# A three-layer graph network: deeper rings, shared PSUM banks, longer pipelines, and layer three's weights applied in stage two

**Profile.** One profiled execution on the slowest core, in us unless ns is written; L12 is line 12 of the kernel. 1 busy time (PEld: TensorE's weight loads), 2 busy tenths in 40 slices (PEclk: granted clock), 3 DMA queues, 4 the chain that ended last, 5 costly groups with the idle time before them and its releaser, 6 DMA issues. The chain is left out here.

```text
span 2746.6 us, 51338 instructions
## 1 busy us (share of the span) xinstructions
PE 1918.0 (70%) x12372; PEld 1702.1 (62%) x12372; DVE 2000.9 (73%) x8287; ACT 1398.6 (51%) x3735; POOL 1844.6 (67%) x1800
## 2 busy tenths in 40 slices
PE   0003888778886777777777999999994556656655
PEld 0002777677775666666666888888884555555555
DVE  8988555555554555555557999999995778888777
ACT  4794333333332222222223666666666777777766
POOL 1105777777776777777767777777755666676664
PEclk9999999999998999999998999999996888888788
DMA  6684777777775777777776888888884666666665
GB/s 215 234 308 154 227 217 219 220 219 220 220 212 169 215 214 228 217 222 220 216 214 201 260 260 261 259 258 264 251 241 132 159 159 159 164 167 167 157 157 137
DMA packets 600968, 576.10 MB, mean 210 GB/s; under 512 B 83395, under 2 KB 561301, under 8 KB 600640
## 3 DMA queue, kind: packets, MB, share of 16 engines
q1 hardware_dynamic: 402272, 337.58, 40.8%
q0 software_dynamic: 57280, 105.90, 17.2%
q10 hardware_dynamic: 141120, 129.32, 13.7%
HBM read 378.74 MB, written 207.75 MB: 214 GB/s over the span
## 5 line engine op out<-in xcount | busy, mean ns | idle before, releaser
L619 POOL DMA_INDIRECT rows<-tab,idx x1323 | 1381.2, 1044 | 532.4 <-issue 376.9
L834 PE MATMUL bank<-mask,rows 128*128 128x128 f32 (+1 forms) x3528 | 666.9, 327 | 312.1 <-DMA rows<-tab,idx 284.7
L834 PEld LDWEIGHTS bank<-mask,rows 128*128 128x128 f32 x3528 | 559.4, 200 | 397.6 <-issue 286.8
L1235 DVE TENSOR_TENSOR sage<-bank,sage 128x256 f32<-128x256 f32 x588 | 247.7, 421 | 534.1 <-PE bank L834 529.6
L619 POOL DMA_INDIRECT rows<-tab_c,idx x441 | 443.5, 1006 | 238.3 <-issue 125.2
L707 ACT ACTIVATE sage<-bank,b_col 128x256 f32<-128x256 f32 x392 | 185.8, 474 | 723.2 <-PE bank L860 718.9
L1215 DVE TENSOR_SCALAR mask<-iota,dcol 128x256 f32<-128x256 f32 (+1 forms) x1323 | 417.6, 349 | 0.1
L935 PE MATMUL bank<-ident,mask 128*128 128x128 f32 x784 | 157.7, 335 | 273.2 <-ACT mask L767 273.1
L935 PEld LDWEIGHTS bank<-ident,mask 128*128 128x128 f32 x784 | 104.8, 168 | 298.9 <-ACT mask L767 287.7
L767 ACT ACTIVATE mask<-cut_w,rows 128x256 f32<-128x256 bf16 (+1 forms) x441 | 186.1, 474 | 188.6 <-issue 112.2
L945 PE MATMUL bank<-rows,sage 128*128 128x131 f32 x1568 | 259.7, 321 | 1.7 <-ACT sage L787 1.6
(11 more groups left out here) (210 smaller groups left out, 3299.2 us busy)
## 6 DMA issues: line engine op xcount, KB each, us to landing
sage<-inv_d SPq DMA_DIRECT2D x588, 128.0 KB
turned<-sage ACTq DMA_DIRECT2D x392, 128.0 KB
tab<-sage ACTq DMA_DIRECT2D x392, 128.0 KB
sage<-turned SPq DMA_DIRECT2D x392, 128.0 KB
tab_c<-sage ACTq DMA_DIRECT2D x196, 132.0 KB
own_w<-tab_c SPq DMA_DIRECT2D x196, 132.0 KB, 2.3
tab<-sage SPq DMA_DIRECT2D x49, 512.0 KB, 3.4
xin<-tab SPq DMA_DIRECT2D x196, 128.0 KB
```

Of the source, the lines that this page charges most:

```text
L619: eng.indirect_dma_start(out=rows[:, s.win[w], 0:width], out_offset=None, in_=table, in_offset=bass.IndirectOffsetOnAxis(ap=idx[:, s.w + w ...
L834: m = eng.matmul(to[:, a:b], rows[:, s.win[w], 0:D], mask[:, s.mw[w], c:c + b - a], start=(w == 1), stop=(w == 2))
L1235: eng.tensor_tensor(agg_t[:, o.r, :], ps[:, 0:TILE], own_t[:, o.v, :], ALU.add).then_inc(S["sum_v"], 1)
```

**Old kernel.**

- time, median of 3 runs: 2742.31 us (2738.61 to 2745.36)
- profiled execution: its own time, its span: 2748.35 us, 2746.6 us
- granted TensorE clock, mean: 0.925
- busy share of PE, DVE, ACT, POOL: 70%, 73%, 51%, 67%
- PE, DVE, POOL busy in 350 to 1000 us (stages one and two): 509.96, 355.07, 490.59 us of 650
- the same in 1650 to 2060 us (stage three): 396.96, 397.69, 305.28 us of 410
- the same in 2060 to 2746 us (stage C): 400.36, 533.65, 443.48 us of 686
- DMA share, GB/s in the same three stretches: 73%, 213; 86%, 255; 59%, 156

**Task.**

```python
# x [50000,128] f32; 100000 edges (src, dst), sorted by dst, self loops among them
h = relu(layernorm(x))
for Wl, b, Wr in three layers:                   # SAGE convolutions
    agg = segment_sum(h[src], dst) * inv_deg     # mean over the in-edges
    h = leaky_relu(agg @ Wl.T + b + h @ Wr.T, 0.01)
x1 = x + h
g = relu(layernorm(x1)) @ W                      # graph attention, one head
e = leaky_relu((g @ att_src)[src] + (g @ att_dst)[dst], 0.2)   # and a self loop for each node
alpha = softmax of e over the edges of each dst
out = x1 + segment_sum(g[src] * alpha, dst) + bias
```

**Patch.** The change enlarges the rings (`OWN` 7 to 8; most rings of 4 become 6, those of 2 become 4), puts two tiles into each PSUM bank in the layers (`half`), and moves the steps of the pipelines apart: the last step of stage one goes from 9 to 14 tiles back, of stage two to 16, of stage three from 11 to 18. Stage two applies layer three's two weight matrices to its own result (one 256-column matmul per half tile, in place of the transpose), and stores the neighbour part as the table and the own part, times the inverse degree and with the bias, as `turned`; stage three then sums gathered rows and needs no dense matmul. Stage three stores its rows twice (`tab_c` by node, `own_p` by pair), and stage C loads `own_p`. In stage C scores have two sets of slots and PSUM three banks in place of two.

```diff
 def sums(s, ph):            # TensorE
     eng.wait_ge(S["mask_done"], (ph - 1) * NG + s.t + 1)
-    wait(eng, S["sum_v"], kept(ph, s.t, len(ps_agg[ph])))
+    wait(eng, S["sum_v" if ph < LAYERS else "z_a"], gone(ph, s.t))
     rows_there(eng, s, ph)
-    to = ps_agg[ph][s.t % len(ps_agg[ph])]
+    to = half(ps_agg, s.t)
+    if ph == LAYERS:
+        for j in range(2):
+            for n in range(2):
+                m = eng.matmul(to[:, j * D:(j + 1) * D], mask[:, s.mw[j + n], (1 - n) * P:(2 - n) * P],
+                               rows[:, s.win[j + n], 0:D], start=(n == 0), stop=(n == 1))
+        m.then_inc(S["agg_done"], 1)
+        return
...
-    o = s.at(-3)
+    o = s.at(-5)
     if o.there:             # dense matmuls of stages one and two
...
-    o = s.at(-7)
+    o = s.at(-11)
     if o.there:
         eng.wait_ge(S["l_v"], ka + o.t + 1)
+        if ph == 2:
+            wait(eng, S["n_cp"], kept(ph, o.t, RING))
+            wait(eng, S["ro_v"], 2 * o.t - 7)
+            for j in range(2):
+                m = eng.matmul(ps_yr[o.r][:, j * TILE:(j + 1) * TILE],
+                               new_t[:, o.v, j * P:(j + 1) * P], wcat[:, LAYERS - 1, :],
+                               start=True, stop=True)
+            m.then_inc(S["tr_done"], 1)
+            return
...
 def phase_3(s):             # TensorE
     if s.there:
         sums(s, LAYERS)
-    o = s.at(-3)
-    if o.there:
-        own_there(eng, o, LAYERS)
-        eng.wait_ge(S["t_v"], ka + o.t + 1)
-        eng.wait_ge(S["z_a"], kept(LAYERS, o.t, 2))
-        to = ps_zz[LAYERS][o.b]
-        eng.matmul(to[:, 0:TILE], ones_b[0:SP, :], b_row[:, :, :].rearrange("p j d -> p (j d)"),
-                   start=True, stop=False)
-        for j in range(2):
-            of_j = to[:, j * D:(j + 1) * D]
-            eng.matmul(of_j, own_t[:, o.v, :].rearrange("p (n j) -> p j n", j=2)[:, j, :],
-                       wcat[:, LAYERS - 1, D:2 * D], start=False, stop=False)
-            m = eng.matmul(of_j, agg_t[:, o.r, :].rearrange("p (n j) -> p j n", j=2)[:, j, :],
-                           wcat[:, LAYERS - 1, 0:D], start=False, stop=(j == 1))
-        m.then_inc(S["dense_done"], 1)
...
 # ScalarE, stage two, in place of the copy of the transposed tile
+    yr = ps_yr[o.r]
+    for j in range(2):
+        eng.activation(y_own[:, o.r, j, :], yr[:, j * TILE:j * TILE + D], ACT.Copy, scale=inv_of(o, j))
+    eng.activation(new_h[:, o.n, :, :], pair(yr, D, TILE), ACT.Copy).then_inc(S["n_cp"], 1)
...
 # ScalarE, stage three
-    eng.activation(act[:, o.b, :, :], pair(ps_zz[LAYERS][o.b], D, D), ACT.Copy).then_inc(S["z_a"], 1)
+    for j in range(2):
+        a = eng.activation(agg_t[:, o.n, j * D:(j + 1) * D], half(ps_agg, o.t)[:, j * D:(j + 1) * D],
+                           ACT.Copy, scale=inv_of(o, j))
...
-    eng.dma_start(pair_rows(tab_c, o.t), g_c[:, o.r, :, :]).then_inc(S[f"st{o.r}"], 16)
+    eng.dma_start(node_rows(tab_c, o.t), g_c[:, o.n, :, :]).then_inc(S[f"st{o.n}"], 16)
+    eng.dma_start(pair_rows(own_p, o.t), g_c[:, o.n, :, :]).then_inc(S[f"st{o.n}"], 16)
...
 # VectorE, stage two
+    eng.tensor_tensor(r_own[:, r.v, :, :], y_own[:, r.r, :, :],
+                      ps_yr[r.r][:, :].rearrange("p (j w) -> p j w", j=2)[:, :, D:2 * D], ALU.add)
...
+    eng.tensor_tensor(r_own[:, r.v, :, :], r_own[:, r.v, :, :],
+                      b_bc[:, LAYERS - 1, :].unsqueeze(1).to_broadcast([P, 2, D]), ALU.add)
...
 # VectorE, stage three
-    if o.there:
-        with_own(o, LAYERS)
...
-    if o.there:
-        mean(o, LAYERS)
...
+        own_there(eng, f, LAYERS)
+        eng.tensor_tensor(agg_t[:, f.n, :], agg_t[:, f.n, :], own_t[:, f.v, :], ALU.add)
...
 # SyncE, stage C
-    eng.dma_start(own_c[:, g.q, :, :], node_rows(tab_c, g.t)).then_inc(S[f"cl{g.q}"], 16)
+    eng.dma_start(own_c[:, g.q, :, :], pair_rows(own_p, g.t)).then_inc(S[f"cl{g.g}"], 16)
...
-    eng.dma_start(x1c[:, g.n, :, :], node_rows(x1_d, g.t)).then_inc(S[f"cx{g.n}"], 16)
+    eng.dma_start(x1c[:, g.n, :, :], pair_rows(x1_d, g.t)).then_inc(S[f"cx{g.n}"], 16)
...
 # ScalarE and TensorE, stage C
-    wait(eng, S["zm_done"], s.t - 2)
+    wait(eng, S["zm_done"], s.t - SG - 2)
...
-    wait(eng, S["pv_done"], o.t - 2)
+    wait(eng, S["pv_done"], o.t - SG - 2)
...
-    wait(eng, S["mt_a"], s.t - 1)
+    wait(eng, S["mt_a"], s.t - 2)
```

More of the change, by code:

```diff
@@ L42 @@
 NRING = 6
-OWN = 7
+OWN = 8
 NT = -(-N // P)
@@ L315, in build, with half, both, gone @@
         rden = sb("rden", [P, 2])
-        low = sb("low", [P, P])
+        spare = mask[:, :, :].rearrange("p r e -> p (r e)")
+        low = spare[:, 0:128]
         se = sb("se", [P, 2], I32)
[L320 to L325, removed]
+        g_row = spare[:, 128:260]
+        g_dst = spare[:, 260:392]
+        g_sum = spare[:, 392:524]
+        g_new = spare[:, 524:656]
+        g_node = spare[:, 656:788]
+        g_init = spare[:, 2068:2332].rearrange("p (j c) -> p j c", j=2)
         df = sb("df", [P, 1])
-        wide = sb("wide", [P, P])
-        same = sb("same", [P, P])
-        tmp = sb("tmp", [P, P])
+        wide = spare[:, 788:916]
+        same = spare[:, 916:1044]
+        tmp = spare[:, 1044:1172]
         g1 = sb("g1", [P, 8])
         w_idx = sb("w_idx", [P, 1], I32)
[L332 to L336, removed]
+        g_x = spare[:, 1172:1300]
+        g_x1 = spare[:, 1300:1428]
+        g_x1b = spare[:, 1428:1556]
+        g_h = spare[:, 1556:1684]
+        g_t = spare[:, 1684:1940]
         g_st = sb("g_st", [P, 6])
         g_mv = sb("g_mv", [P, 2])
-        g_out = sb("g_out", [P, D])
+        g_out = spare[:, 1940:2068]
         bank = [ctx.enter_context(nc.psum_tensor(f"bank{i}", [P, 512], F32)) for i in range(8)]
-        ps_agg = [None, bank[0:2], bank[0:3], bank[0:2]]
-        ps_zz = [None, bank[3:5], bank[3:6], bank[3:5]]
+        ps_agg = bank[0:2]
+        ps_zz = bank[3:5]
         ps_own = [bank[2], bank[5]]
         ps_n = bank[6:8]
-        ps_g = [bank[2], bank[5]]
-        ps_z = [bank[0], bank[1]]
+        ps_yr = [bank[2]] + bank[5:8]
+        ps_g = bank[2:6]
+        ps_z = [bank[0], bank[1], bank[3]]
         ps_e = bank[2]
         ps_o = bank[4:8]
+        def half(of, t):
+            at = t % 2 * TILE
+            return of[t // 2 % 2][:, at:at + TILE]
+        def both(t):
+            return t // 2 * 2 + 2
+        def gone(ph, t):
+            return (ph - 1) * NG + max(t // 2 * 2 - 2, 0)
         def pair(bk, w=D, stride=D):
@@ L368, in build @@
         general += [f"gn_{n}{k}" for k in range(LAYERS + 2) for n in ("ld", "st")]
-        main = [f"{n}{k}" for n, ring in (("ol", OWN), ("sq", OWN), ("il", RING), ("cl", RING)) for k in range(ring)]
+        main = [f"{n}{k}" for n, ring in (("ol", OWN), ("sq", OWN), ("il", NRING)) for k in range(ring)]
         S.update((n, S[of]) for n, of in zip(general, main, strict=True))
@@ L392, in kept, with inv_of @@
             return (ph - 1) * NG + max(t - ring + 1, 0)
+        def inv_of(o, j):
+            at = (2 * (o.t % 2) + j) * HALF + o.t // 2
+            return inv_n[:, at:at + 1]
         def node_rows(a, t):
@@ L468, in fast_sync, with load_own, load_inv @@
                 for v in range(OWN):
[L469 to L479, removed]
+                    wait(eng, S[f"sq{v}"], 16 * (ph - 1) * in_phase(v, OWN))
+                def load_own(g):
+                    wait(eng, S["dense_done" if ph < LAYERS else "sum_v"], kept(ph, g.t, OWN))
+                    eng.dma_start(own_t[:, g.v, :], turned[(ph - 1) % 2][g.t * P:(g.t + 1) * P, :]
+                                  ).then_inc(S[f"ol{g.v}"], 16)
+                def load_inv(g):
+                    wait(eng, S["t_v"], kept(ph, g.t, NRING))
+                    eng.dma_start(inv_b[:, g.n, :], inv_d[g.t, :].partition_broadcast(P)
+                                  ).then_inc(S[f"il{g.n}"], 16)
                 def phase(s):
-                    for g in ahead(s, 5):
+                    for g in ahead(s, 6):
                         if ph == 1 and g.there:
-                            wait(eng, S["ot_done"], g.t - RING + 1)
-                            eng.dma_start(xin[:, g.r, :, :], pair_rows(tab[0], g.t)).then_inc(S[f"x_ld{g.r}"], 16)
+                            wait(eng, S["ot_done"], g.t - NRING + 1)
+                            eng.dma_start(xin[:, g.n, :, :], pair_rows(tab[0], g.t)).then_inc(S[f"x_ld{g.n}"], 16)
                     if ph == 1 and s.t == 0:
@@ L490, in phase @@
                         eng.wait_ge(S["inv_st"], 16)
[L491 to L498, removed]
+                    for g in ahead(s, 4):
+                        if ph > 1 and g.there:
+                            load_own(g)
+                    for g in ahead(s, 3):
+                        if ph < LAYERS and g.there:
+                            load_inv(g)
+                    for g in ahead(s, 3):
+                        if ph == LAYERS and g.there:
+                            wait(eng, S["x1_v"], g.t - NRING + 1)
```

(120 more changed lines are left out.)

253 lines of the change are left out of this document (115 added, 138 removed).

**Predicted.** GpSimd issuing gathers was taken to bound the three layers. 2742 - 13 (stage three) + 10 (stage two) + 20 (draining) - 10 (stage C loads) - 4 (looser waits) = 2745 us, range 2695 to 2790.

**Effect.** The kernel now needs 3.0% more time.

The changed kernel took 2821.98 us (median of 8 runs, 2819.62 to 2834.76) against 2740.5 us for the kernel before in the same comparison: 1.0304 times as long, interval 1.028 to 1.0328. It is slower by about 81 us. The profiled execution has a span of 2827.2 us.

What follows compares the result with a forecast made beforehand.

Steps and rivals of the forecast that it cites:

- GpSimd's chain of gathers bounds the layers, and deeper rings can't shorten it: Three layers: GpSimd issuing gathers is the bound, so deeper rings and looser waits mostly can't shorten stages one and two.
- A gather costs 1.33 us, and stays at that since no gather is touched: Stage two: 1.33 us a gather, 2.25 gathers and 3.0 us a tile, with every gather left in place.
- two more adds on VectorE in stage two: Stage two: VectorE gains two adds, with no time of their own in the sum.
- The row that its sum used: GpSimd in stage two before the change: 225 gathers fill 300 us, 1,030 ns busy, 63.5 us of issue gaps.
- Stage two pays 10 us through TensorE: Two transposes become two 256-column matmuls; TensorE gains about 0.85 us a tile, nearing the gathers' 3.0 us; put at 10 us.
- The way to a slower end: TensorE limits stage two at 3.2 us a tile, total about 2780 us; slower by over 0.3% had chance 0.37.
- Stage three gives 13 us: Stage three: less VectorE and TensorE work; if gathers return from 1.36 to 1.33 us, 441 save some 13 us.
- The longer pipelines cost 20 us in draining: Stage ends: pipelines drain before the next gathers; stage two's end 14 us where 3 were, smaller extras elsewhere, 20 us estimated.
- a smaller extra: The two stage ends other than stage two's: smaller drain extras, included in the 20 us, not sized singly.
- Stage C's loop over the twelve slots stays: Stage C: a gather waits for the tile ten before, 65.7 us in 150 tiles; twelve slots stay, so this stays.
- the 10 us forecast: Stage C: larger packets for its loads may give 10 us back.

**Why the prediction was wrong.**

The prediction was no change to speak of, 2745 us; the measured time was 2822 us, 3.0% over the kernel before and above the range given (2695 to 2790). Two costs explain it. The gather instructions of GpSimd became longer, because more of VectorE's instructions fell on their beginnings and in longer runs: 52 us in the layer stages (stage one 596.5 to 617.3 us, two 589.8 to 613.5, three 597.5 to 605.4). And the gaps between the last gather of a stage and the first of the next grew by 42 us, in the main with the step distances; stage C gave 14 us back. With a PSUM bank per tile and shorter distances the kernel took 2786 us, and with the new bias add of stage two cut to 4 of 128 columns besides, 2757 us, 1.0044 of the time before.

- **GpSimd's chain of gathers bounds the layers, and deeper rings can't shorten it: right.** Gathers follow each other at 0.30 us in every layer stage, before and after, and GpSimd waited for TensorE for 2.4 to 8.5 us in 300 us before and 2.1 to 4.0 after.
- **A gather costs 1.33 us, and stays at that since no gather is touched: wrong, and this is the main step that failed.** The 0.30 us between gathers is fixed, the gather is not. It is held up when a VectorE instruction with both inputs in SBUF runs in its first 0.2 us, and then ends 0.85 to 0.91 us after that instruction, or after the second or third of a run without a pause: so did 223 of the 228 gathers of stages one and two that took over 1.12 us. The mean gather went from 1048 to 1096 ns in stage one and from 1033 to 1087 ns in stage two, or from 1.35 and 1.34 us to 1.40 and 1.39 us a gather with the 0.30 us behind it, 21 and 24 us in the two stages. With VectorE's multiplication by the inverse degree (the mean) and its leaky ReLU cut to 8 of 256 columns, they were 1022 and 1033 ns. The prediction counted two more adds on VectorE in stage two, but gave them no price. The row that its sum used had the price in it: a mean of 1030 ns beside a usual 997 ns was already a stretch, and it should have been asked what made it.
- **What changed VectorE's pattern was different in the two stages.** In stage one it was the shared PSUM banks: VectorE starts when the sum of a pair is done and works on two tiles without a pause, and 23 gathers were held through two instructions, none before. With a bank per tile alone, stage one's gathers fell from 617.3 to 592.3 us. In stage two it was the moved weights: the bias add that they bring held 44 gathers by itself, and it joins the mean and the leaky ReLU in one run. Cut to 4 columns in the kernel with a bank per tile and shorter distances, it took the stage from 612.3 to 587.8 us.
- **Stage two pays 10 us through TensorE: the stage paid 24, and not through TensorE.** The wide matmuls stayed when the narrow bias add brought the stage back to 587.8 us. The way to a slower end that the prediction named, TensorE as the limit of stage two at 3.2 us a tile, did not happen: it was busy for 265 of 300 us, and GpSimd waited 4.0 us for it.
- **Stage three gives 13 us: it lost 8.** Its mean gather was expected to come down once the multiplication by the inverse degree is gone; it went from 1051 to 1069 ns. One instruction less on VectorE did not mean one less that can hold a gather: ScalarE now takes the edge sum out of PSUM, so VectorE's add of the node's own rows (the row below, 1600 to 1900 us) has both inputs in SBUF, and a tile still has four wide instructions of this kind. In the trace that add held 44 of the stage's 119 gathers over 1.12 us, for 10.6 of the 28.8 us by which the 119 exceeded the usual 1.0 us (before, 96 gathers and 19.6 us, none by this add); with shorter distances, where the mean rose to 1092 ns, it held 90 for 22.5 us. No run leaves the add out, so this is read from the traces and not tested.

```profile
L1357 DVE TENSOR_TENSOR sage<-sage 128x256 f32<-128x256 f32 x93 | 36.2, 390 | 0.0
```

- **The longer pipelines cost 20 us in draining: right in direction, half the size, and at the end of stage three by another way.** The gaps grew by 42.3 us, of which the end of stage two, put at some 11 us by its wide matmuls, took 10.6 (4.6 came back when those matmuls moved from 11 to 8 tiles back); the end of stage three, called a smaller extra, took 24.7. With the distances shortened alone, all three gaps together fell from 102.0 to 60.5 us, where the kernel before has 59.7, but the time only from 2822 to 2811 us, as the gathers of stages two, three and C became longer. Much of the end of stage three was not the drain of the last tiles but the sums running late: the last sum of edges ended 21 us after the last gather (before 8 us, with shorter distances 4 us), and the last mask 15 us after it (before 1 us after, with shorter distances 8 us ahead of it). In stage three VectorE waited 65.6 us for the stores of its own results, and TensorE's matmuls 111.5 us for masks that VectorE then built late (before, from 1500 to 2050 us, none and 1.8 us). The rows of the changed kernel, waits from 1560 to 2100 us:

```profile
PE bank L881 <- DVE mask L1272: 111.5, 47, 4.5
DVE r_own L1378 <- DMA x_d<-r_own: 65.6, 78, 2.3
```

  With the shorter distances the wait for the stores is gone from this view, and that of TensorE's matmuls for masks is 6.6 us. A reading of the code, which no run tested by itself: SyncE issues the store of a tile only behind a load that waits for VectorE two steps on, so VectorE met a store just issued. The mean granted TensorE clock was also lower, 0.894 in place of 0.925 over the whole execution and 0.76 in place of 0.88 in the last gap; what part of that gap this makes stays open.
- **Stage C's loop over the twelve slots stays: right.** Gathers still wait 59.6 us for TensorE in 500 us. Stage C's gathers lasted 638.6 us in place of 652.4 in the profiled execution, near the 10 us forecast; but the five variants of the changed kernel, with the same code there, showed 643.7 to 651.1 us, so how much of the gain is the change's stays open.

The Trainium skill has a rule for such a stretch: its page "SBUF — State Buffer", section "SBUF: two separate sides", says that VectorE and GpSimd share one pair of SBUF ports, locked for a whole instruction by whichever starts first, by VectorE for instructions in a 2-port mode or with two SBUF inputs when GpSimd reads SBUF too. This trace agrees in which instructions hold a gather up (two SBUF inputs: mean, leaky ReLU, bias add) and in that 179 of the 223 held gathers above ended at a fixed time after one of them. That 44 were held through two or three in a row goes beyond a lock for one instruction; and gathers of 1.00 us that overlap a mask, a mean and a leaky ReLU in their last part show that a gather is exposed for only a part of its time.

**What to carry to other kernels.**

Where an engine that issues gathers is the limit, its instruction's time is not a constant: compare its mean with its median, and look at what VectorE does as the long ones begin. Batching tiles to save waits, or moving a cheap VectorE add into a stage, can cost more there than the instruction's own time (a 0.41 us add that no engine waited for: cut to 4 of 128 columns, it gave 24.5 us back in 196 tiles). Count the VectorE instructions with both inputs in SBUF: an operand moved from PSUM to SBUF adds one. A longer step distance is paid at each stage's end, so before adding one, look in the trace for an engine on the limiting chain that waits for what the distance would hide; here GpSimd had waited for TensorE for only 2.4 to 8.5 us in 300 us.

**What the runs showed of the hardware that was not expected.**

- An indirect gather of 128 rows takes 0.99 to 1.00 us on GpSimd in most cases, and 1.15 to 1.30 us when one VectorE instruction with two SBUF inputs (256 columns, 0.41 us) runs in its first 0.2 us, 1.45 or 1.75 us through two in a row, 2.08 us through three. It ends 0.85 to 0.91 us after the instruction that held it. A VectorE add with one operand in PSUM (L1291, L1320) in the same place held none of 70 gathers of stages one and two.
- The moment counts, and not the amount of work: with a bank per tile, the number of gathers of stage one that are 0.23 to 0.30 us too long went from 49 to 20, and from 24 to 3 for those of 0.7 to 0.9 us, though VectorE does the same work.
